# Local attention units spread over the batch, and their mask applied behind the exponential on VectorE

### Which function is being tuned?

```python
def _L0_attn_a_ref(x, ...):                    # 16 heads of 8, window 64
    h = rmsnorm(x, norm_w)
    q, k, v = h @ Wq, h @ Wk, h @ Wv           # (B, T, 16, 8)
    lin = linear_attention_causal(taylor(q @ Wqf), taylor(k @ Wkf), v)
    win = sliding_window_attention(q, k, v)    # softmax over keys t-64 .. t
    return x + concatenate([lin, win]) @ Wout
```

### What does the change do?

The local units of every batch but the first stand at places 5, 7, 11 and 15 of the 16, with the linear ones between them; in the first batch they stay last. The jobs between the units move: `back`, `out` and the last `norm` of the batch before now lie in the second half of a batch. The mask products of the local scores are gone; after the exponential VectorE takes the minimum of the weights with a table that holds 0 where a key is not allowed and 3e38 elsewhere. The minimum of a unit stands in VectorE's order ahead of the jobs of the next unit, and the unit's sums wait for it. The negmax transfers are issued by ScalarE at places 2 and 3 (first batch: 10 and 11) and no longer by SyncE, and `k2` is loaded behind `q` and `k`.

```diff
+def unit_order(b):
+    if b == 0:
+        return list(range(UNITS))
+    local = {5: 0, 7: 1, 11: 2, 15: 3}
+    linear = iter(range(LIN_UNITS))
+    return [LIN_UNITS + local[pos] if pos in local else next(linear) for pos in range(UNITS)]
...
+    first = {1: [("turn", 2, 0)], 3: [("proj", 2, 0), ("proj", 2, 1)], 5: [("proj", 2, 2), ("v", 1, 0)], 8: [("negmax", 0, 0)]}
     for b in range(B):
...
+        later = {0: [("negmax", b, 0), ("turn", b + 2, 0)], 1: [("proj", b + 2, 0)], 2: [("proj", b + 2, 1)],
+                 3: [("norm", b - 1, 0), ("norm", b - 1, 1)], 4: [("v", b + 1, 0)],
+                 6: [("proj", b + 2, 2), ("norm", b - 1, 2)], 8: [("norm", b - 1, 3)], 9: [("back", b - 1, 0)],
+                 10: [("back", b - 1, 1)], 13: [("out", b - 1, 0)]}
+        for pos, n in enumerate(ORDER[b]):
             jobs += [("unit", b, n, 0, 0), ("unit", b, n, 1, 2)]
...
+            for kind, c, m in (later if b else first).get(pos, []):
+                if c < B:
+                    extra(kind, c, m)
+            if b == 0 and 2 <= pos < 8:
+                jobs += [("max", 0, m, 0, 4) for m in ((pos - 2,) if pos < 6 else (2 * pos - 8, 2 * pos - 7))]
+            if pos >= 8 and b + 1 < B:
+                jobs.append(("max", b + 1, pos - 8, 0, 4))
...
             for b in range(B):
-                negmax(b)
                 if b + 2 < B:
                     store_all(b + 2)
                     sp.wait_ge(stored[b % 2], SPLIT * (b // 2 + 2))
-                    sp.wait_ge(exped, scores_read(b, NL - 1, 1))
-                    load_k2(b + 2)
                     sp.wait_ge(exped, scores_read(b, NU - 1, 1))
                     load_q(b + 2)
                     load_k(b + 2)
+                    load_k2(b + 2)
...
+                if kind == "unit" and a == 0 and PLACE[b][n] == (2 if b else 10):
+                    store_negmax(b)
+                if kind == "unit" and a == 0 and PLACE[b][n] == (3 if b else 11):
+                    load_negmax(b)
...
+            def limit_weights(b, n):
+                if (b, n) == (0, NL):
+                    dve.wait_ge(limit_s, 1)
+                for a in range(2):
+                    dve.wait_ge(exped, scores_read(b, n, a))
+                    w = prob[:, unit_no(b, n) % RP, a, :].rearrange("p (h t) -> p h t", h=2)
+                    V.tensor_tensor(w, w, limit[:].rearrange("p w q -> p (w q)").unsqueeze(1).broadcast_to([P, 2, T]),
+                                    ALU.min).then_inc(limited, 1)
...
+                if kind == "unit" and a == 0 and unit_no(b, n) and unit_at(unit_no(b, n) - 1)[1] >= NL:
+                    limit_weights(*unit_at(unit_no(b, n) - 1))
...
             def win_scores(u, j, a, slot):
                 p = j + 4 * a
-                for f, n in ((0, 1), (1, NW - 1)):
-                    for hh in range(2):
-                        eye = identb[half_of(hh), half_of(hh)].unsqueeze(1).broadcast_to([HALF, n, WIN])
-                        nc.tensor.matmul(sc[:, slot + hh, WIN * f:WIN * (f + n)], maskq[half_of(hh), f, :], eye,
-                                         start=f == 0, stop=False, skip_group_check=True)
                 for w in range(NW):
                     for hh in range(2):
                         rows = slice(HALF * hh, HALF * hh + ROWS + PARTS)
                         mm = nc.tensor.matmul(sc[:, slot + hh, WIN * w:WIN * w + WIN], ks[u][rows, T * p + WIN * w:T * p + WIN * w + P],
-                                              qs[u][rows, p, WIN * w:WIN * w + WIN], start=False, stop=True,
-                                              skip_group_check=True)
+                                              qs[u][rows, p, WIN * w:WIN * w + WIN], start=True, stop=True)
                 return mm
...
                 else:
-                    pe.wait_ge(exped, scores_read(b, n, 1))
-                sums(b % 2, n).then_inc(pv_s, 1)
+                    pe.wait_ge(limited, limits(b, n))
+                sums(b % 2, n, unit_no(b, n) % RP).then_inc(pv_s, 1)
```

More of the change, by code:

```diff
@@ L112 @@
 SPLIT = 16 * 18
+LIN_UNITS, UNITS = 12, 16
+def unit_order(b):
[4 more added lines that the diff above has]
+    return [LIN_UNITS + local[pos] if pos in local else next(linear) for pos in range(UNITS)]
+ORDER = [unit_order(b) for b in range(B)]
+PLACE = [{n: pos for pos, n in enumerate(order)} for order in ORDER]
 def plan():
-    LIN_UNITS, UNITS = 12, 16
     opening = [("feat", 0, 0, 0), ("kweight", 0, 0, 0), ("turn", 0, 0, 0), ("k2weight", 0, 0, 0), ("proj", 0, 0, 0),
@@ L126, in extra @@
         side[0] = 9 - side[0]
+    first = {1: [("turn", 2, 0)], 3: [("proj", 2, 0), ("proj", 2, 1)], 5: [("proj", 2, 2), ("v", 1, 0)], 8: [("negmax", 0, 0)]}
     for b in range(B):
-        behind, after, ahead = b > 0, b + 1 < B, b + 2 < B
-        for n in range(UNITS):
-            jobs += [("unit", b, n, 0, 0), ("unit", b, n, 1, 2)]
[L132 to L158, removed]
@@ L196, in build_attention @@
         maskq = sb("maskq", [P, NW, P], BF16)
+        limit = sb("limit", [P, NW, WIN])
         vpad = [sb(f"vpad{u}", [P, NW, H, 32]) for u in range(2)]
@@ L234, in build_attention @@
         masked_s = sem("lin_masked")
+        limit_s, limited = sem("limit_ready"), sem("local_weights_limited")
         mjob, tjob, ujob, njob, bjob, ojob = (sem(n) for n in (
@@ L246, in unit_no, with unit_at, copies, limits @@
         def unit_no(b, n):
-            return b * NU + n
+            return b * NU + PLACE[b][n]
+        def unit_at(k):
+            return k // NU, ORDER[k // NU][k % NU]
+        def copies(b, kind, half_no):
+            ends = {(0, 0): NL // 2 - 1, (0, 1): NL - 1, (1, 0): NL + 1, (1, 1): NU - 1}
+            order = sorted(ends, key=lambda kh: PLACE[b][ends[kh]])
+            return 4 * b + order.index((kind, half_no)) + 1, ends[kind, half_no]
         def scores_read(b, n, a):
             return 2 * unit_no(b, n) + a + 1
+        def limits(b, n):
+            return 2 * ((NU - NL) * b + n - NL) + 2
         def masks(b, n):
@@ L393, in _ @@
             nc.gpsimd.memset(maskq[:, 0, 0:WIN], NEG).then_inc(maskq_s, 1)
+            ch.link(nc.gpsimd.memset(limit[:], 3.0e38))
+            ch.link(nc.gpsimd.affine_select(out=limit[0:WIN], in_=limit[0:WIN], compare_op=ALU.is_ge, fill=0.0, base=0,
+                                            pattern=[[0, NW], [-1, WIN]], channel_multiplier=1))
+            ch.link(nc.gpsimd.affine_select(out=limit[WIN:], in_=limit[WIN:], compare_op=ALU.is_ge, fill=0.0, base=0,
+                                            pattern=[[0, NW], [1, WIN]], channel_multiplier=-1))
+            nc.gpsimd.memset(limit[0:WIN, 0, :], 0.0).then_inc(limit_s, 1)
             ch.link(nc.gpsimd.memset(vpad[1][:], 0.0))
@@ L413, in _ @@
                     for kc, col in LIN[n % len(LIN)]:
-                        m = prob[:, n % RP, a, :].rearrange("p (h n) -> p h n", h=2)[:, :, col:col + P]
+                        m = prob[:, unit_no(b, n) % RP, a, :].rearrange("p (h n) -> p h n", h=2)[:, :, col:col + P]
                         sel = nc.gpsimd.affine_select(out=m, in_=m, compare_op=ALU.is_ge, fill=0.0, base=0,
@@ L432, in _, with store_negmax, load_negmax @@
         def _(act):
+            def store_negmax(b):
+                act.wait_ge(split_s, b + 1)
+                act.dma_start(negmax_dram[b], nm[:, b % 2].rearrange("k c q -> k (c q)")).then_inc(nm_stored[b % 2], 16)
+            def load_negmax(b):
+                u = b % 2
+                act.wait_ge(nm_stored[u], 16 * (b // 2 + 1))
+                rows = negmax_dram[b].rearrange("(h k) (c f q) -> h f c k q", h=2, f=2, q=WIN)
+                for hh in range(2):
+                    lo = HALF * hh + ROWS
+                    for f in range(2):
+                        act.dma_start(qs[u][lo:lo + PARTS, :, :].rearrange("c m (w f q) -> c f (m w) q", f=2, q=WIN)[:, f],
+                                      rows[hh, f]).then_inc(nm_loaded[u], 16)
             for kind, b, n, a, slot in jobs:
@@ L468, in _ @@
                         w = max(col + (TPB - kc) * P for kc, col in LIN[n % len(LIN)])
-                        nc.scalar.activation(prob[:, n % RP, a, :].rearrange("p (h n) -> p h n", h=2)[:, :, 0:w],
+                        nc.scalar.activation(prob[:, unit_no(b, n) % RP, a, :].rearrange("p (h n) -> p h n", h=2)[:, :, 0:w],
                                              sc[:, slot:slot + 2, 0:w],
@@ L472, in _ @@
                     else:
-                        nc.scalar.activation(prob[:, n % RP, a, :], wide(slot), ACT.Exp, scale=float(HD) ** -0.5)\
+                        nc.scalar.activation(prob[:, unit_no(b, n) % RP, a, :], wide(slot), ACT.Exp, scale=float(HD) ** -0.5)\
                             .then_inc(exped, 1)
@@ L499, in tokens_in, with copy_sums @@
                 h.then_inc(hn_s, 1)
[L501 to L504, removed]
+            def copy_sums(b, kind, half_no):
```

(35 more changed lines are left out.)

### Where does the old version spend its time?

How to read it: one execution, slowest core, us unless ns; L and a number is a source line. 1 busy time by engine, 2 the same in 40 slices (tenths; PEclk the granted TensorE clock), 3 DMA queues, 4 the chain that set the end, 5 groups by cost and what they waited for, 6 DMA issues and landing times. The chain is left out here.

```text
span 895.1 us, 23618 instructions
## 1 busy us (share of the span) xinstructions
PE 726.1 (81%) x9107; PEld 506.4 (57%) x9107; DVE 489.7 (55%) x1110; ACT 410.6 (46%) x593; POOL 401.3 (45%) x646
## 2 busy tenths in 40 slices
PE   5777898989898999995918999960899482999994
PEld 2333545454545455544817999950444381999994
DVE  6855455555554553504584555533499657455552
ACT  2244576767676777780203333311665121333331
POOL 4845142424242425241215666621596413566662
PEclk9876899999999999997558999985799655899997
DMA  5783444534344442001982222204000225222220
GB/s 167 154 196 98 103 125 96 147 73 129 82 107 109 107 122 48 7 4 28 242 202 63 66 67 66 65 27 106 1 0 1 56 40 105 63 63 67 65 62 2
DMA packets 67500, 74.51 MB, mean 83 GB/s; under 512 B 11643, under 2 KB 60413, under 8 KB 65088
## 3 DMA queue, kind: packets, MB, share of 16 engines
q1 hardware_dynamic: 59856, 57.81, 27.4%
q0 software_dynamic: 6240, 14.93, 6.1%
q10 hardware_dynamic: 1296, 0.27, 0.2%
HBM read 40.63 MB, written 32.80 MB: 82 GB/s over the span
## 5 line engine op out<-in xcount | busy, mean ns | idle before, releaser
L469 ACT ACTIVATE prob<-scores 128x768 f32<-128x768 f32 (+1 forms) x192 | 165.1, 882 | 81.6 <-PE scores L602 80.4
L415 POOL TENSOR_SCALAR_AFFINE_SELECT prob<-prob 128x256 f32<-128x256 f32 x256 | 100.6, 408 | 206.6 <-ACT prob L469 204.8
L1131 PE MATMUL ffn_up<-ffn_xTs,ffn_w1c 128*128 128x128 f32 x1248 | 156.8, 280 | 1.0 <-DVE ffn_xTs L1102 1.0
L1131 PEld LDWEIGHTS ffn_up<-ffn_xTs,ffn_w1c 128*128 128x128 f32 x1248 | 150.0, 197 | 1.5 <-issue 1.5
L650 PE MATMUL acc<-prob,vpad 128*32 128x64 f32 (+4 forms) x3072 | 132.8, 303 | 13.1 <-issue 12.3
L1077 ACT ACTIVATE ffn_sa<-ffn_up 128x512 f32<-128x512 f32 x78 | 46.6, 597 | 156.9 <-PE ffn_up L1131 156.9
L573 DVE TENSOR_REDUCE mx<-scores 128x8 f32<-128x1024 f32 x64 | 78.3, 1224 | 71.5 <-PE scores L631 71.4
L1142 PE MATMUL ffn_y_ps<-w2s,ffn_hgT 128*128 x624 | 89.9, 287 | 4.1 <-DVE ffn_hgT L1113 2.0
L1042 POOL DMA_INDIRECT ffn_xt<-ffn_xn_dram,tokens x78 | 76.3, 978 | 35.5 <-issue 23.2
L1142 PEld LDWEIGHTS ffn_y_ps<-w2s,ffn_hgT 128*128 128x128 f32 x624 | 75.5, 191 | 21.7 <-issue 21.6
L650 PEld LDWEIGHTS acc<-prob,vpad 128*32 128x32 f32 x3072 | 56.7, 112 | 41.6 <-issue 31.0
(11 more groups left out here) (216 smaller groups left out, 1119.8 us busy)
## 6 DMA issues: line engine op xcount, KB each, us to landing
parts_dram<-parts SPq DMA_DIRECT2D x144, 128.0 KB, 1.9
k2s<-parts_dram SPq DMA_DIRECT2D x16, 384.0 KB, 4.6
qs<-parts_dram SPq DMA_DIRECT2D x16, 384.0 KB, 4.7
ks<-parts_dram SPq DMA_DIRECT2D x16, 384.0 KB, 4.6
ffn_xn_dram<-xn SPq DMA_DIRECT2D x8, 516.0 KB, 9.7
ffn_xn_dram<-X SPq DMA_DIRECT2D x8, 512.0 KB, 9.7
w1s<-in_L_ffn_w_dram SPq DMA_DIRECT2D x8, 512.0 KB, 9.0
w2s<-in_L_ffn_w_dram SPq DMA_DIRECT2D x8, 256.0 KB, 8.4
```

The costliest lines, as they stand in the source:

```text
L415: sel = nc.gpsimd.affine_select(out=m, in_=m, compare_op=ALU.is_ge, fill=0.0, base=0, pattern=[[0, 2], [1, P]], channel_multiplier=-1)
L469: nc.scalar.activation(prob[:, n % RP, a, :].rearrange("p (h n) -> p h n", h=2)[:, :, 0:w], sc[:, slot:slot + 2, 0:w], ACT.Square, bias=1. ...
L1131: mm = nc.tensor.matmul(up[:, s % 2, a, P * k:P * k + P], w1c[:, s % 2, a, P * k:P * k + P], xT[:, s % R, :], start=True, stop=True)
```

### How long did it take before?

| | |
|---|---|
| time, median of 3 (lowest to highest) | 899.86 us (896.58 to 900.97) |
| profiled execution: its time, its span | 896.83 us, 895.1 us |
| TensorE products: busy, share of the span | 726.1 us, 81% |
| VectorE | 489.7 us, 55% |
| ScalarE | 410.6 us, 46% |
| GpSimd | 401.3 us, 45% |
| mean granted TensorE clock | 0.88 of full speed |

### What was expected?

TensorE was taken to bound the attention. Mask products saved 14.7 us, against 4 for batch 0, 2.5 for the last unit's minimums at the end and 2 for negmax: -6.2 us, hence 893.5 us, range 878 to 908.

### What happened to the run time?

The edit cost 9.2% of the run time.

The changed kernel takes 980.09 us (974.35 to 982.07) against 900.41 us measured beside it: a ratio of 1.092 (95% interval 1.0859 to 1.0981), some 80 us slower.

The account below looks back on a forecast made before the run.

Parts of the forecast that it names:

- Some 10 us a batch fit into VectorE's idle time: On VectorE in the attention: of the added minimums, some 10 us a batch were to fit into its idle time.
- The price: Two minimums a unit on VectorE, priced like a reduction of 1.224 us each: 2.45 us a unit, 78 us in all.
- the unit's sums, as forecast, hardly wait for them: TensorE's unit sums come three units later, over 7 us, so they were rarely to wait for the minimums.
- the 4 us charged there: Batch 0, four local units together beside maxima: VectorE needs 3.7 us a unit against 2.46, some 4 us lost.
- The saving of 14.7 us by the mask products: Mask products removed from TensorE's order: 0.23 us in each of 64 halves of local units, 14.7 us saved.
- I charge about 0.3 us a batch: Negmax transfers occupy ScalarE's queue for 0.45 + 1.39 us a batch; charged about 0.3 us, 2 us in all.
- The strongest way to a slower end: Minimums ahead of VectorE's next reduction hold the maxima's banks, stalling TensorE 22 us, so about 914 us; slower 0.23 overall.
- Spreading the units may win a little more: Local units set beside linear ones share out their ScalarE load of two 1.024 us exponentials; possible extra gain, no size given.

### Why was the prediction wrong?

The forecast was a gain of 6 us, to 893.5 us; the kernel became 9.2% slower, about 80 us. Taken back one after the other, the parts cost, as shares of the time before (the first two steps to within about 0.8%, the last two to within about 1%):

| taken back, each on top of the one above | ratio to before | given back |
|---|---|---|
| nothing (the change) | 1.092 | |
| last norm ahead of the maxima | 1.067 | 2.5%, 22 us |
| back and out ahead of the maxima, too | 1.045 | 2.2%, 20 us |
| negmax transfers issued by SyncE | 1.027 | 1.7%, 16 us |
| mask products in place of the minimum | 1.002 | 2.5%, 23 us |

The shares hold for this order of taking back only, since the parts make each other dearer. With the mask products put back first and all else left as changed, the kernel took 928.22 us, a ratio of 1.038: the minimum then gives back 5.4%, some 48 us.

**The main cause is TensorE standing at the one pair of PSUM banks that the max jobs take, around four small jobs whose new places the prediction had no term for; the minimum ahead of their readers makes each stand longer.** The last norm, the two backs (transposes of the normalised sums) and out were moved to the half of the batch in which a max job, the scores whose maxima VectorE takes, follows every unit. All of them write to the pair of banks that the max job takes whole. So TensorE, which takes the list in its order, waits for the job's reader ahead of the max job and, at out, for the max job's reader ahead of it. In the changed kernel these waits are 45.6 us; moving the four jobs ahead of the maxima removes them and gives back 4.7% (980 to about 940 us on the same scale). Without the minimum such waits are still there, but the norm's is at most 1.7 us and not 3.9. That the shared banks, and not a fuller second half of the batch, make the four jobs dear is read from what released these waits; no run gave the jobs banks of their own, and putting them between the halves of a unit gained nothing clear of noise (973.22 us). Before the change these jobs stood among units without maxima, with one bank each in turn. The step that failed is the list of terms: the sum put the new places of these jobs at nothing, without a reason, and counted the minimum's waits from how busy VectorE is, while the jobs' places change who waits for whom and hardly how busy an engine is. It should have gone through the list of jobs and asked who holds the bank that the next job takes. The Trainium skill, Perfetto Trace Analysis, section Optimizing Tensor Performance (Matmuls), says that independent groups of products should rotate through different PSUM banks so that one's evacuation overlaps the next one's products; the trace agrees: without that rotation the evacuations stand bare, as 45.6 us of waits.

**"Some 10 us a batch fit into VectorE's idle time" took a mean for a place.** The price was right: two minimums take 2.56 us, against 2.45 estimated, and 81.4 us in all against 78. VectorE's share shows that they fit, and the unit's sums, as forecast, hardly wait for them (TensorE's products 1.2 us in all). But they stand in VectorE's order ahead of what TensorE does wait for: the normalisation (3.65 us lost at one place), the next reduction, the split of negmax. In the old order of units the minimum in place of the mask products costs 1.4%; with the units spread, the four jobs out of the way and SyncE issuing negmax 2.5%, a difference within the noise of the two; with the jobs among the maxima and negmax on ScalarE 5.4%. In the first batch, where its local units still stand together, the negmax of the next batch is split 2.8 us later than before (108.46 against 105.70 us), which is in line with the 4 us charged there. The saving of 14.7 us by the mask products was not measured by itself; it is inside these net figures.

**"I charge about 0.3 us a batch" for negmax on ScalarE's queue was far too little.** The estimate had the issue times of SyncE's queue (0.45 + 1.39 us), and left out that ScalarE waits for the store to land before it may issue the loads. The median landing of the store, from 160 to 400 us, rose from 1.9 to 4.4 us, and ScalarE stood still for 1.1 to 4.3 us in five of the batches. Giving the transfers back to SyncE, ahead of the next loads of q and k, gave back 1.7%, about 2 us a batch, and even that is net of 6.3 us that TensorE then waits for the later k loads. This loss, too, hangs on the minimum. With the minimum out and the transfers still on ScalarE at the same places, the store landed after 1.9 us again and ScalarE stood once, for 2.3 us: with the minimum the last step of negmax's split on VectorE starts 4.0 to 4.4 us after the first of the two q loads, not 2.1 to 2.7 us, and the store then comes behind the second q load instead of ahead of it.

**The strongest way to a slower end was named, and its mechanism was right.** The minimums ahead of the next reduction were to hold the maxima's banks twice a batch, 1.4 us each and 22 us in all (on top of 893.5 us that is 915.5, not the 914 written). With the four jobs out of the way that wait is seen from 90 to 430 us: 14 times, two a batch, 1.25 us each, 17.5 us, against 3.2 us of it at the max jobs of the changed kernel, where the other waits come first. The minimum's net price there, 23 us, is near it. Yet that is little over a quarter of the loss.

**"Spreading the units may win a little more" did not happen.** With the units spread, and the mask products, SyncE's negmax transfers and jobs ahead of the maxima as before, the kernel takes 893.81 us against 894.31 us: a ratio of 1.0019 (0.9977 to 1.0060).

**A lower clock came with the waits.** TensorE, at 82 to 84 busy us of 90 before, was idle for a fifth of the time after, and its granted clock in the stretches from 180 to 360 us fell from 1.00 and 0.98 to 0.78 and 0.88 of full speed, between the levels of 1.2 and 2.4 GHz. The same value products of 512 columns take 714 ns on average where they took 605 (before from 90 to 395 us, after from 90 to 400 us: busy us, mean ns):

```profile
L650 PE MATMUL acc<-prob,vpad 128*32 128x512 f32 x220 | 29.4, 605 | 0.0
L681 PE MATMUL acc<-prob,vpad 128*32 128x512 f32 x160 | 25.5, 714 | 0.0
```

TensorE's busy time over the program rose by 18.0 us (726.1 to 744.1) although 256 products fewer are issued. This part goes with the waits: with the four jobs ahead of the maxima and the negmax transfers on SyncE the granted clock was 0.98 from 180 to 360 us again. It was not taken apart by a run of its own.

### What carries over to other kernels?

When jobs are moved in a list that several engines follow in order, write beside each the bank it fills, the engine that empties it and what stands ahead of that reader in its engine's order; a job between two users of the same bank can cost a hand-over on both sides, however idle the engines look. Take the parts of a change back in more than one order before giving each a price: here the minimum was worth 2.5% or 5.4%, by what was left beside it. Work given to an idle engine is priced by what stands behind it at that moment, not by the share of the time that is free. A transfer that an engine must wait for is priced by its landing at its new place, beside whatever is in flight there.

### What did the runs show of the hardware?

GpSimd's select over the linear weights grew from 408 ns on average to 608 ns, and single ones to 2195 ns, with the minimums beside it; the median stayed at 406 ns, so a few selects make the whole difference. One such pair of two minimums and two selects, 2.56 and 2.75 us long, stands in the timeline at 256.79 us of the changed kernel. From 90 to 400 us, the changed kernel, and then spread units without the minimum:

```profile
L420 POOL TENSOR_SCALAR_AFFINE_SELECT prob<-prob 128x256 f32<-128x256 f32 x157 | 92.4, 608 | 185.7 <-ACT prob L493 185.3
...
L535 DVE TENSOR_TENSOR prob<-prob,limit 128x1024 f32<-128x1024 f32 x46 | 58.7, 1314 | 26.1 <-ACT prob L497 26.1
```

```profile
L436 POOL TENSOR_SCALAR_AFFINE_SELECT prob<-prob 128x256 f32<-128x256 f32 x220 | 90.5, 424 | 193.5 <-ACT prob L505 192.7
```

The Trainium skill, SBUF — State Buffer, section Who interferes with whom, says that a VectorE instruction with two SBUF inputs contends with a GpSimd instruction that reads SBUF, and that the ports they share are locked exclusively. The trace agrees: the selects are slow only with the minimum, both of whose inputs lie in SBUF, among them (608 ns against 424 ns). In the old order, where the minimums fall among local units that have no selects, the mean stayed at 417 ns. TensorE waited for a select only 0.8 us in all from 90 to 440 us, so this slowing is not seen to have cost it time.

A landing depends on what else is in flight, also from another queue. From 160 to 400 us of the changed kernel ScalarE issued the store of negmax about 1 us behind the second of SyncE's two q loads, and the store landed after 4.3 to 4.8 us, four times of four. With the mask products back and no minimum it was issued ahead of that load, and landed after 1.9 to 2.6 us, five times of five. One of each (changed kernel, 4.5 us to the landing; no minimum, 2.5 us):

```profile
170.54 0.32 SPq L302 DMA_DIRECT2D qs<-parts_dram  x1
171.52 0.46 ACTq L441 DMA_DIRECT2D negmax_dram<-nm  x1
```

```profile
211.18 0.47 ACTq L441 DMA_DIRECT2D negmax_dram<-nm  x1
211.71 0.32 SPq L302 DMA_DIRECT2D qs<-parts_dram  x1
```

The Trainium skill, DMA: Bandwidth & Descriptors, section Issuing engines are not separate DMA queues, has the same rule: transfers of several engines share the DMA engines. The 4.3 to 4.8 us agree with it.
